# Attention's PSUM banks divided anew: three for scores and one for projections, with four projection pieces and their copies at other places

**Profiler page.** How to read it: one execution, slowest core, us unless ns; L and a number is a source line. 1 busy time by engine, 2 the same in 40 slices (tenths; PEclk the granted TensorE clock), 3 DMA queues, 4 the chain that set the end, 5 groups by cost and what they waited for, 6 DMA issues and landing times. The chain is left out here.

```text
span 1400.9 us, 27871 instructions
## 1 busy us (share of the span) xinstructions
PE 1214.0 (87%) x7802; PEld 748.5 (53%) x7802; DVE 1051.3 (75%) x4316; ACT 763.1 (54%) x1698; POOL 700.1 (50%) x1119
## 2 busy tenths in 40 slices
PE   5783995589999999999999999999999976773995
PEld 4663764235555555555555555555555435663773
DVE  6874885368878878878878878887887727874895
ACT  5772663225555555555555555555565536772663
POOL 3774676224444444543553553543544313774776
PEclk9996998669999999999999999999999987996998
DMA  9424563265565555555556556555545318224663
GB/s 315 155 86 148 164 196 108 75 153 151 140 151 160 144 146 161 148 141 166 148 137 170 145 136 169 146 136 159 156 122 156 80 40 266 81 85 141 179 192 96
DMA packets 150664, 204.92 MB, mean 146 GB/s; under 512 B 19738, under 2 KB 125617, under 8 KB 150385
## 3 DMA queue, kind: packets, MB, share of 16 engines
q1 hardware_dynamic: 119312, 116.31, 27.5%
q0 software_dynamic: 28320, 84.18, 23.8%
q10 hardware_dynamic: 2880, 2.66, 0.7%
HBM read 82.70 MB, written 71.86 MB: 110 GB/s over the span
## 5 line engine op out<-in xcount | busy, mean ns | idle before, releaser
L1210 ACT ACTIVATE at_probs<-bank 128x512 f32<-128x512 f32 (+1 forms) x768 | 389.6, 526 | 351.3 <-PE bank L1327 350.8
L1042 DVE CUSTOM_DVE_ANT_0 at_masked<-bank,at_causal 128x128 bf16<-128x128 f32 (+3 forms) x1024 | 460.9, 482 | 102.6 <-PE bank L1311 99.0
L930 POOL TENSOR_SCALAR_AFFINE_SELECT at_probs<-at_probs 128x256 f32<-128x256 f32 x512 | 202.4, 420 | 438.1 <-ACT at_probs L1210 436.7
L1325 PE MATMUL bank<-at_qs,at_ks_hi 97*128 97x512 f16 (+3 forms) x1024 | 310.0, 303 | 5.4 <-ACT at_probs L1210 2.5
L1327 PE MATMUL bank<-at_qs,at_ks_lo 96*128 96x512 f16 (+3 forms) x1024 | 281.8, 301 | 0.0
L1311 PE MATMUL bank<-at_ks_hi,at_qs 96*128 96x128 f16 (+3 forms) x1024 | 267.7, 304 | 5.5 <-DVE at_nmax L1042 3.6
L605 PE MATMUL bank<-ffn_we,f_sxT 128*128 x568 | 157.4, 402 | 11.5 <-issue 8.9
L1325 PEld LDWEIGHTS bank<-at_qs,at_ks_hi 97*128 97x128 f16 x1024 | 99.2, 97 | 114.2 <-issue 47.9
L252 POOL DMA_INDIRECT routed<-f_rows,f_row_i x128 | 124.4, 972 | 67.9 <-DVE f_row_i L435 35.7
L1341 PE MATMUL bank<-at_probs,at_v 128*32 128x512 f32 (+3 forms) x2048 | 152.6, 439 | 2.4 <-POOL at_probs L930 1.4
L1327 PEld LDWEIGHTS bank<-at_qs,at_ks_lo 96*128 96x128 f16 x1024 | 101.0, 99 | 93.9 <-issue 47.8
(11 more groups left out here) (128 smaller groups left out, 1908.8 us busy)
## 6 DMA issues: line engine op xcount, KB each, us to landing
f_srow<-routed SPq DMA_DIRECT2D x130, 130.0 KB, 2.4
at_qs<-at_rot_q POOLq DMA_DIRECT2D x64, 256.0 KB, 3.2
at_ks_hi<-at_rot_k_hi POOLq DMA_DIRECT2D x64, 256.0 KB, 4.5
at_ks_lo<-at_rot_k_lo POOLq DMA_DIRECT2D x64, 256.0 KB, 5.3
f_rows<-in_x SPq DMA_DIRECT2D x16, 512.0 KB, 8.9
at_x<-x SPq DMA_DIRECT2D x16, 512.0 KB, 4.8
scratch_k_hi<-at_k_hi SPq DMA_DIRECT2D x32, 256.0 KB, 3.3
scratch_k_lo<-at_k_lo SPq DMA_DIRECT2D x32, 256.0 KB, 3.4
```

Of the source, the lines that this page charges most:

```text
L930: nc.gpsimd.affine_select(out=tiles, in_=tiles, compare_op=ALU.is_ge, fill=0.0, base=0, pattern=[[0, 2], [1, P]], channel_multiplier=-1).t ...
L1042: last = nc.vector.tensor_tensor_reduce(masked[:, (p - (p > 2)) % 2, at:at + n], bank[:, at:at + n], causal[:, T - n:T], 1.0, MASKED, ALU. ...
L1210: nc.scalar.activation(probs[:, g % 2, hq, at:at + n], SC[(s + j) % 2][:, 0:n], ACT.Exp, scale=SCALE).then_inc(probs_ready, 1)
L1325: nc.tensor.matmul(bank[:, at:at + n], ks_hi[:, slot, keys], qs[:, slot, kt * P:T], start=True, stop=False)
```

**Starting point.**

| | us |
|---|---|
| median of 3 runs | 1398.36 |
| the 3 runs | 1397.85, 1398.36, 1409.02 |
| the profiled execution's own time | 1402.91 |
| span of the profile | 1400.9 |
| one attention batch in the middle (703.40 to 756.80) | 53.40 |

**Computes.**

```python
def reference(x, ffn weights, attention weights):      # x: 16 x 512 x 256, float32
    x = x + 0.5 * ffn(layernorm(x))
    x = x + attn(layernorm(x))
    x = x + 0.5 * ffn(layernorm(x))

def attn(x):                                           # 16 heads of 16, rotary part of 32
    c_kv = x @ W_kv_down                               # 256 -> 128
    k_rope = rotary(c_kv @ W_k_rope, cos, sin)
    k = (c_kv @ W_k_up).reshape(Bb, Tt, NH, HD)
    v = (c_kv @ W_v_up).reshape(Bb, Tt, NH, HD)
    q = (x @ W_q).reshape(Bb, Tt, NH, HD)
    q_rope = rotary(x @ W_q_rope, cos, sin)
    scores = einsum('bqhd,bkhd->bhqk', q, k) + einsum('bqr,bkr->bqk', q_rope, k_rope)[:, None]
    w = softmax(where(causal, -inf, scores / sqrt(HD + D_R)))
    return einsum('bhqk,bkhd->bqhd', w, v).reshape(Bb, Tt, D_MODEL) @ W_o

def ffn(x):                                            # one of 8 experts per token
    probs = softmax(x @ Wg + bg)
    e = argmax(probs)
    return relu(x @ We[e] + be[e]) * probs[e]
```

**Modification.** SC gets three banks instead of two, and piece j always uses bank j, so a score waits for the exp of the slot before, three pieces back, instead of two. PJ keeps one bank of its own; the second is O, and it serves only up to batch 1's second query projection, ahead of attention's loop; from there on all projections go through one bank. The pieces of xT's second half, of the down projection (both halves), of both key projections and of the first value projection are put one piece later, and with them the copies of xT's second half, the down projection, both keys and the first values, each by one piece, and two of VectorE's subtractions. TensorE's first `weigh` also waits for the second bank to be free of projections.

```diff
--- before.py
+++ after.py
@@ -710,10 +710,11 @@
         o_n = sb("o_n", [P, NG // 2, T])
         res = sb("res", [P, TT, D])
 
-        SC = psum[0:2]
-        MX = psum[2:5]
-        O = psum[5]
-        PJ = psum[6:8]
+        SC = psum[0:3]
+        MX = psum[3:6]
+        O = psum[6]
+
+        PJ = (psum[7], O)
 
         row_of_ones = sem("row_of_ones")
         set_up = sem("set_up")
@@ -765,17 +766,25 @@
         N_ROPE = 3
 
 
-        LATE = {(1, 0): (U_Q1, 0), (1, 1): (U_Q1, 1), (2, 1): (U_V[0], 0), (6, 1): (U_V[1], 0)}
-        EARLY = {(8, 0): (U_XT[0], 0), (8, 1): (U_XT[1], 0), (9, 0): (U_CKV, 0), (9, 1): (U_CKV, 1),
+        LATE = {(1, 0): (U_Q1, 0), (1, 1): (U_Q1, 1), (2, 2): (U_V[0], 0), (6, 1): (U_V[1], 0)}
+        EARLY = {(8, 0): (U_XT[0], 0), (8, 2): (U_XT[1], 0), (9, 1): (U_CKV, 0), (9, 2): (U_CKV, 1),
                  (11, 0): (U_QKR, 0), (11, 1): (U_QKR, 1), (13, 0): (U_Q0, 0), (13, 1): (U_Q0, 1),
-                 (14, 1): (U_K[0], 0), (15, 1): (U_K[1], 0)}
-        LATE_COPY = {(1, 2): U_Q1, (2, 2): U_V[0], (6, 2): U_V[1]}
-        EARLY_COPY = {(8, 1): U_XT[0], (8, 2): U_XT[1], (9, 2): U_CKV, (13, 2): U_Q0, (14, 2): U_K[0], (15, 2): U_K[1]}
+                 (14, 2): (U_K[0], 0), (15, 2): (U_K[1], 0)}
+        LATE_COPY = {(0, 0): U_K[1], (1, 2): U_Q1, (3, 0): U_V[0], (6, 2): U_V[1]}
+        EARLY_COPY = {(8, 1): U_XT[0], (9, 0): U_XT[1], (10, 0): U_CKV, (13, 2): U_Q0, (15, 0): U_K[0]}
         OUTPUT = {(5, 1): (0, 0), (5, 2): (0, 1), (7, 0): (1, 0), (7, 1): (1, 1)}
 
+        pj_uses = [0, 0]
+        pj_use = {}
+        for b in range(NB):
+            for u in range(N_U):
+                bank = u % 2 if (b, u) < (1, U_Q1) else 0
+                pj_use[b, u] = bank, pj_uses[bank]
+                pj_uses[bank] += 1
+
         def pj(b, u):
 
-            return u % 2, N_U // 2 * b + u // 2
+            return pj_use[b, u]
 
         def mx(G, p):
 
@@ -985,7 +994,8 @@
                 def ln_apply(b, half):
                     dve.wait_ge(ln_rstd, b + 1)
                     if b:
-                        dve.wait_ge(pj_ready[1], pj(b - 1, U_XT[1])[1] + 1)
+                        bank, before = pj(b - 1, U_XT[1])
+                        dve.wait_ge(pj_ready[bank], before + 1)
                     for t in range(2 * half, 2 * half + 2):
                         last = nc.vector.tensor_scalar(xn[:, t, :], x[:, t, :], mv[:, t, 0:1], rstd[:, t:t + 1],
                                                        ALU.subtract, ALU.mult)
@@ -1105,7 +1115,7 @@
                             if b and (s, j) in ((6, 0), (8, 0)):
                                 output(b - 1, (s - 6) // 2)
                             if b + 1 < NB:
-                                if (s, j) == (0, 0):
+                                if (s, j) == (0, 1):
                                     second_part(b + 1, U_K[1])
                                 if (s, j) == (2, 0):
                                     second_part(b + 1, U_Q1)
@@ -1121,7 +1131,7 @@
                                     rotate(b + 2, (s - 11) * (j + 1))
                                 if (s, j) == (14, 0):
                                     second_part(b + 2, U_Q0)
-                                if (s, j) == (15, 0):
+                                if (s, j) == (15, 1):
                                     second_part(b + 2, U_K[0])
 
                 nc.vector.memset(ones_row[:], 1.0)
@@ -1171,11 +1181,11 @@
                     src, done = PJ[bank], (pj_free[bank], 1)
                     if u in U_XT:
                         if u == U_XT[0] and b:
-                            act.wait_ge(pj_ready[U_Q1 % 2], pj(b - 1, U_Q1)[1] + 1)
+                            act.wait_ge(pj_ready[pj(b - 1, U_Q1)[0]], pj(b - 1, U_Q1)[1] + 1)
                         dst = xT[:, u, :]
                     elif u == U_CKV:
                         if b:
-                            act.wait_ge(pj_ready[U_V[1] % 2], pj(b - 1, U_V[1])[1] + 1)
+                            act.wait_ge(pj_ready[pj(b - 1, U_V[1])[0]], pj(b - 1, U_V[1])[1] + 1)
                         dst = ckvT[:]
                     elif u in (*U_Q, *U_K):
                         if u == U_Q0 and b:
@@ -1207,7 +1217,7 @@
                     act.wait_ge(sc_ready, N_SC * b + 3 * s + j + 1)
                     n = K_N[2] if j == 2 else T
                     at = j * T
-                    nc.scalar.activation(probs[:, g % 2, hq, at:at + n], SC[(s + j) % 2][:, 0:n], ACT.Exp,
+                    nc.scalar.activation(probs[:, g % 2, hq, at:at + n], SC[j][:, 0:n], ACT.Exp,
                                          scale=SCALE).then_inc(probs_ready, 1)
 
                 def body(b):
@@ -1240,7 +1250,7 @@
                             first_rotary_part(0, part)
                     else:
                         copy_out(0, u)
-                for u in range(U_Q1):
+                for u in range(U_K[1]):
                     if u == U_QKR:
                         for part in range(2):
                             first_rotary_part(1, part)
@@ -1256,7 +1266,7 @@
                 def project(b, u, c=None):
 
                     bank, before = pj(b, u)
-                    if not c and (b or u >= 2):
+                    if not c and before:
                         pe.wait_ge(pj_free[bank], before)
                     out = PJ[bank]
                     if u in U_XT:
@@ -1315,9 +1325,9 @@
 
                 def score(b, slot, j):
 
-                    if b or slot or j == 2:
-                        pe.wait_ge(probs_ready, N_SC * b + 3 * slot + j - 1)
-                    bank = SC[(slot + j) % 2]
+                    if b or slot:
+                        pe.wait_ge(probs_ready, N_SC * b + 3 * slot + j - 2)
+                    bank = SC[j]
                     for kt in ((0,), (1, 3), (2,))[j]:
                         at = K_OFF[kt] - j * T
                         n = K_N[kt]
@@ -1336,6 +1346,8 @@
                     if g == 0:
                         for u in U_V:
                             wait_out(pe, b, u)
+                    if b == 0 and g == 0:
+                        wait_out(pe, 1, U_K[0])
                     for kt in range(TT):
                         for hq in range(GH):
                             last = nc.tensor.matmul(O[32 * hq:32 * hq + 32, kt * P:T], v[:, b % 2, kt, GH * g + hq, :],
```

**Estimate beforehand.** The prediction took attention to be bound by TensorE. Per batch 2.8 us added and 1.2 removed, in 14 batches, made 22 us; it took 18, giving 1416 us, range 1396 to 1430.

**Outcome.** New time over old: 1.0241, so slower.

The changed kernel takes 1433.9 us (median of 4 runs, 1430.94 to 1438.46) against 1398.99 us of the kernel before, the median of 4 on the same chip: 1.0241 times as long, 95% interval 1.0212 to 1.0271. It is 34.9 us slower.

A forecast was written before the change was run, and what follows sets the result against it.

The forecast's parts named there:

- the five waits: In attention, new TensorE waits ahead of projections from having one projection bank fewer: 2.8 us added per batch.
- The worst term: Second key projection, waiting for an exp, 0.6 us copy and 0.7 us subtraction against 1.65 us of work: 0.8 us.
- What the third score bank removes: Scores' waits for the exp two pieces back in attention: 1.2 us a batch removed, at most 2.4.
- My strongest way to the other side: New waits fall where VectorE or exps hold TensorE: under 1 us cost, 2.4 us removed, 1378 us; over 1% faster: 0.12.
- The sum: Per attention batch 2.8 us added and 1.2 removed, in 14 batches: 22 us slower, of which 18 was taken.
- my cut: The forecast slowdown over attention's 14 batches was lowered from the summed 22 us to 18 us.
- the whole exp wait: All waits of attention's scores for exps removed, at most 2.4 us a batch, leaving the kernel 6 us slower.

**Why the prediction was right in its direction and too small in its size.**

I predicted 1416 us, 17 us slower, with a range up to 1430; measured were 1433.9 us, 34.9 us slower. The direction and the mechanism hold, the size does not. What failed is the sum of the new waits and what it left out: 39 us were put down for the five waits and measured were 45.5, nothing was put down for the projections running longer once they had waited (5.5 us) or for VectorE (4.2 us), and 4 us were taken off for no reason.

- **The main cause.** After the change TensorE, on which the attention stage depends, waits five times in each of 14 batches ahead of a projection: 3.22 us in a batch in the middle and, summed over attention, gaps of 46.6 us where the kernel before had 1.1; the projections that waited also ran 5.5 us longer. Four of the five wait for the one projection bank, until ScalarE has copied it and, for queries and keys, VectorE has subtracted from it; the fifth, the down projection, waits for its operand, whose copy was moved behind the next slot's first exp: with two projection banks at the changed places its wait alone was left, 9.2 us. With the same banks and the pieces, copies and subtractions placed so that none of them waits, the kernel took 1384.43 us where the kernel before took 1402.27: the whole loss was gone, and 17.8 us more. So it is not the division of the banks that costs, but that division with this order of work.

- **The new waits: right in kind, too small.** I had 0.5, 0.6, 0.4, 0.8 and 0.5 us for xT's second half, the down projection, the first and second key projection and the first value projection, 2.8 in all. The trace after has 0.63, 0.66, 0.47, 0.99 and 0.47, 3.22 in all. The worst term is the second key projection, whose exp (from 745.83), copy (from 746.32) and subtraction (747.09 to 747.78) stand in series, while TensorE has work only until 746.84. I had also left out the hand-over from the end of a copy or subtraction to the matmul that waited for it: 0.05 to 0.06 us, and 0.15 at the down projection. Times 14 the step was 39 us; measured are 45.5.

- **What waiting costs besides: put at nothing.** A projection that has waited takes longer, too. From the start of a key projection to the next score were 0.96 us after the change and 0.86 before. With 0.10 us at each key projection and the first value projection and 0.07 at the down projection that is 5.5 us over attention, and it was gone where nothing waited.

- **What the third score bank removes: near, but only as what was left over.** I took 1.2 us a batch, 17 us. The gaps ahead of scores fell from 40.6 to 19.6 us, by 21, or 1.5 a batch. But this is the difference of two larger things that I did not see. With the banks of before, the later places alone made the kernel 26.4 us slower (1428.66 against 1402.27 us), 9 of them at the down projection and 18 ahead of scores, of which 14 behind two copies that had moved from slots with a projection into slots without one, where ScalarE then made TensorE wait for a score bank. The third bank took that away too: it was worth 24 us at the changed kernel's places (1460.37 us without it and 1436 with it, which is the changed kernel's ratio of 1.0241 times the 1402.2 us of the kernel before on the chips of these runs), and 25.4 us where no projection waited (1409.84 against 1384.43 us).

- **What I left out: VectorE.** With fewer waits for exps TensorE can come earlier to the maxima and to the output projection, whose banks VectorE frees. Gaps there rose from 9.5 to 13.7 us; they were 13.7 to 15.1 us in all three kernels with three score banks and 8.2 to 9.5 in all five with two, wherever the pieces stood. This gives back 4.2 us of what the bank removed. My strongest way to the other side, that the new waits would fall into stretches in which VectorE holds TensorE anyway, was wrong: VectorE holds it for some 14 us in all.

- **The sum.** Mine was 22 us, of which I took 18 with no row behind the cut. The measured terms are 45.5 + 5.5 - 21.0 + 4.2 = 34 us, against the 34.9 by which the kernel became slower. Of what was missing 4 us are my cut, 6 the five waits, 5.5 the longer projections and 4 VectorE; the third bank removed 4 us more than my 17. The range failed by the same habit: it allowed for the whole exp wait going (6 us), and for hardly any error in the five waits on the other side.

- **What the moved pieces were worth.** With the changed banks and the old places the kernel took 1445.0 us, 9 us above the changed kernel's 1436; attention took 873.3 us against 864.4. So the shifts by one piece did relieve the one bank, but by far too little, and for the down projection they made a wait that the old places do not have.

- **Reading busy shares.** TensorE's busy time was 52.99 of 53.40 us in a batch, which looks like 0.4 us of idleness, and yet 1.2 us more could be had in each batch: with three score banks, one projection bank and the pieces placed so that no projection waits it took 52.17 us. The Trainium skill, page "Perfetto Trace Analysis", section "Identifying the Most-Contended Engine", says that the busy share of matmuls is a poor measure of the distance to the limit, as they are pipelined; this trace agrees. The same page of the Trainium skill, section "Optimization Strategy", says that a gap which repeats on the engine that should be saturated can mean that SBUF or PSUM does not suffice. Here the same gaps stood ahead of the same projections 14 times, and they did mean a missing bank, but the order in which no projection waits removed them with no bank added.

What stays open: three score banks with two projection banks need a ninth bank beside the three for maxima and the one for outputs, and were not tried. Why a projection that has waited runs longer is not shown either: the late start of its weight load fits, but no run tried it apart.

**What to carry to other kernels.**

Before a buffer is taken from a ring, write down for each of its uses who frees it and how many steps stand in series ahead of that (here exp, copy, subtraction), and set that beside the work that the waiting engine has until then; place the uses so that the second is longer, and only then count what the freed buffer gives. A change of places and a change of buffers should be priced apart and together: here the later places cost 26 us with the banks of before, and with three score banks and one projection bank they saved 9. A copy on an engine that only just keeps up belongs into a stretch in which the engine it feeds is busy with something else.

**What the runs showed of the hardware.**

A transpose, key or value projection that waits for a copy or a subtraction starts 0.05 to 0.06 us behind its end: copy until 721.96, matmul at 722.02; subtraction until 747.78, matmul at 747.83. The down projection starts 0.14 to 0.15 us behind it in each of the 14 batches: copy until 726.62, matmul at 726.77. A projection of several recorded passes that has waited takes 0.07 to 0.10 us longer than the same one that has not (0.96 against 0.86 us from a key projection's start to the next score), and its weight load starts with it or 0.03 us ahead (at 744.23 for a matmul at 744.23) where it otherwise starts further ahead (in the kernel before at 726.23 for a matmul at 726.39). TensorE's granted clock stayed at 1.00 in the batch although it lost 3.2 us in five gaps of up to 1 us.
